# AdaLN adapter and quantised FFN on one core: first loads and VectorE's order in the adapter, casts and carry adds exchanged between engines in the down projection

## The chip, the cores and the metric

The kernel runs on one NeuronCore of a Trainium2 chip. Five engines work side by side, each through its own instructions in order: PE (TensorE, matrix products), DVE (VectorE), ACT (ScalarE), POOL (GpSimd) and SP (SyncE, which here issues nearly all DMA transfers). They meet only at semaphores. The metric is the time of the program on the device in microseconds, the median of the runs.

## The reference

For 16 batches of 512 tokens with 512 features, each with a profile number `itok`:

- adapter: `z = relu(x @ Wd + bd)`, `y = x + z @ Wu + bu`, with the weights of the batch's profile (Wd 512x128, Wu 128x512), then a layer norm over the features with the profile's gain and offset: h;
- FFN on h (512 -> 1536 -> 512): every weight is first quantised to 4 bits in blocks of 32, every activation to 16 bits with one scale over the whole tensor: `gate = q(h @ Wg)`, `up = q(h @ Wu')`, `g = q(gate * q(sigmoid(gate)))`, `o = q(g * up)`, output `x + o @ Wdn`.

The scale over the whole tensor divides the kernel into stages: each must have seen the largest value of all batches before the next can begin.

## The kernel before, in words

**Stages.** The adapter (to 226.28 us of the span, the first matmul of the gate product), the gate product, the up product, and the down projection (from 1176.38 us, its first operation on DVE). PE works in all of them. The FFN products are done with weights and activations split into an upper and a lower f16 part, three matmuls for a product; gate and down use seven block products for a pair of batches where eight would be plain (numbered 1 to 7 in the code).

**Adapter.** A loop over 16 batches b on every engine:

- SP loads `xT` (1 MB, into hT[b]), `wd` (256 KB), `wup` (256 KB), the bias row `bup`, `x_in` (1 MB, four buffers) and `col` (gain, offset). Batch b + 3 is loaded when y_mm(b) is done (line 462 on). The first three batches are issued before the loop, in the order of lines 444 to 461: xT of 0 and 1 with their wd and col, then the bias table, x_in(0), xT(2), wd(2), then the y weights of 0 and 1, x_in(1), col(2), x_in(2) and two of three parts of the gate weights' block table (`load_blocks`). The bias table is split by DVE into three bf16 parts, stored to DRAM (`b_scr`, semaphore bias_out), and a row of it is read back for each batch.
- PE does z_mm(b) (line 1660), y_mm(b) (bias at L1673, product at L1675, into three PSUM banks in turn), transposes(b) (L1683). The order in the loop is z(b + 1), y(b), transposes(b - 1). Before the loop it is z(0), z(1), y(0).
- ACT does relu(b) (L736), norm(b) (L743), evac_h(b) (L751).
- DVE does stats(b) (adds at L1138, bn_stats at L1142, small ones), then the largest value of h of two batches earlier, `reduce_h(b - 2)` (L1170), while POOL computes the reciprocal root `rstd(b)` (L681), then shifts(b) (L1166). PE's y_mm waits for stats' adds to free a bank.
- Beside it the gate weights are prepared: DVE takes block maxima (`block_maxima`, L1062, three parts, one in batch 1 and two in batch 2), makes scales in batches 2 and 3, which go to DRAM and come back spread over partitions with each of six gate units (SP, L387 and L391; 1.5 MB a unit). A unit is quantised by DVE (`unit_quant`, L1098 and L1100, in batches 4 to 8 and 10), summed by POOL (`gate_sums`), its upper part taken by ACT (`gate_upper`), its lower part by DVE one batch later (`gate_lower`, L1115 and L1116). There are two unit buffers; unit d is loaded once gate_lower has freed its buffer (`unit_free`).

**Down projection.** Chunk n (six a pair of batches, 48 in all) of `o` is made so: SP loads the up part (`load_up`, 1 MB, two buffers) and the gate part (0.5 MB); ACT quantises (`quant_up`, L939); DVE multiplies (`quant_o`, L1512); ACT makes the upper part; DVE the lower one. The first pair of batches is done without the seven products ("plain", 48 matmuls a chunk); the upper parts of its chunks 1 to 5 are one cast each, int16 to f16, `cast_o` on ACT (L993), and their lower parts `plain_lower` on DVE. From chunk 6 on the upper is two ACT operations (`upper_o`, L973 and L975) and the lower `lower_o` (L1517). DVE also combines chunks (`combine_o`, L1560) and writes results (`result`, L1569): PSUM times a scale plus x. For pairs 1 to 7 ACT copies PE's partial sums of products 1, 6 and 5 to SBUF (`carry_out`, L988), and POOL adds them to x (`pad`, L710, four a pair: c11, c21, c22, c12) ahead of the four results. The semaphore d_add counts the pads, d_copy the copies.

The order of all of this is written out by hand in each engine's program; no planner is at work.

Of the kernel before, what the change touches and what calls it, by code (L numbers as in the profile page):

```python
# [6 lines left out]
ALU = mybir.AluOpType  # L7
# [3 lines left out]
P = 128  # L11
# [32 lines left out]
XR = 6  # L44
# [3 lines left out]
def adaln_ffn(nc, x, xT, ids, wd_dn, wu_dn, upb, cols, wnat, wtr, wgu, out):  # L48
# [9 lines left out]
    with ExitStack() as ctx:  # L58
# [227 lines left out]
        quant_at = {4: 0, 5: 1, 6: 2, 7: 3, 8: 4, 10: 5}  # L286
        split_at = {b + 1: d for b, d in quant_at.items()}
        unit_load_at = {3: 0, 4: 1, 5: 2, 6: 3, 7: 4, 9: 5}
        unit_free = {2: 1, 3: 2, 4: 3, 5: 5}
# [27 lines left out]
        kinds = ("c11", "c22", "c12", "c21")  # L317
        pads = ("c11", "c21", "c22", "c12")

        def out_count(i, kind):  # L320
# [31 lines left out]
        def _(sp):  # L352
# [45 lines left out]

            def load_wd(b):
                p = profile(b)  # L400
                sp.dma_start(wdn[wd_place(b)], wd_dn[bass.ds(p, 1)].rearrange("a p (k n) -> p (a k) n", n=KB)).then_inc(in_z[wd_place(b)], 16)

            def load_col(b):
                p = profile(b)
                sp.dma_start(col[b % 4], cols[bass.ds(p, 1)].rearrange("a p n -> p (a n)")).then_inc(in_c[b % 4], 16)

            def load_y(b):
                p = profile(b)
                sp.dma_start(wup[b % 2], wu_dn[bass.ds(p, 1)].rearrange("a p n -> p (a n)")).then_inc(in_y[b % 2], 16)
                if b == 0:  # L410
                    sp.wait_ge(bias_out, 16)
                sp.dma_start(bup[b % 2], b_scr[bass.ds(p, 1)].rearrange("a r n -> (a r) n")).then_inc(in_y[b % 2], 16)
# [32 lines left out]
            sp.wait_ge(ids_in, 16)  # L445
            load_wd(0)
            load_col(0)
            load_xT(1)
            load_wd(1)
            load_col(1)  # L450
            sp.wait_ge(bias_ok, 1)
            sp.dma_start(b_scr, bias_part).then_inc(bias_out, 16)
            load_x_in(0)
            load_xT(2)
            load_wd(2)
            load_y(0)
            load_y(1)
            load_x_in(1)
            load_col(2)
            load_x_in(2)  # L460
            load_blocks(0, 0, [0, 1])


            for b in range(B):
                if b + 3 < B:
                    sp.wait_ge(y_done, 4 * b + 4)
                    if b + 3 == 10:
                        sp.wait_ge(scales_ok, 1)
                    if b + 3 == 13:
                        sp.wait_ge(w_val, 6)  # L470
                    if b + 3 == 14:
                        sp.wait_ge(w_lo, 6)
                    load_xT(b + 3)
                    load_wd(b + 3)
                if b + 2 < B:
                    sp.wait_ge(y_done, 4 * b + 4)
                    load_y(b + 2)
                if b + 3 < B:
                    wait(sp, tr_done, 4 * b)
                    load_x_in(b + 3)  # L480
                    wait(sp, h_evac, 4 * b)
                    load_col(b + 3)
                if b == 0:
                    load_blocks(0, 0, [2])
                if b == 3:
                    spill_gate_scales()
                if b in unit_load_at:
                    load_gate_unit(unit_load_at[b])
# [146 lines left out]
        def _(pool):  # L635
# [68 lines left out]
            all_max(om_ok, 1, k("om"), k("oma"), oma_ok)  # L704

            def pad(i, kind):
                q = 4 * i + kinds.index(kind)
                pool.wait_ge(x_moved[q % XR], 32 * (q // XR) + 16)
                pool.wait_ge(d_copy, 6 * (i - 1) + {"c11": 2, "c21": 4, "c22": 6, "c12": 6}[kind])
                nc.gpsimd.tensor_tensor(xr[q % XR], xr[q % XR], carry[kind == "c21"], ALU.add).then_inc(d_add, 1)  # L710

            for i in range(1, B // 2):
                pad(i, "c11")
                pad(i, "c21")
                pad(i, "c22")
                pad(i, "c12")


        @block.scalar
        def _(act):  # L720
# [26 lines left out]
            def evac_h(b, tiles=range(HK)):  # L747
                c = col[b % 4]
                for kt in tiles:
                    act.wait_ge(tr_done, 4 * b + kt + 1)  # L750
                    nc.scalar.activation(hT[b][:, kt, :], psum[:, ptr + kt, :], ACT.Identity,  # L751
                                         scale=c[:, kt:kt + 1], bias=c[:, 4 + kt:5 + kt]).then_inc(h_evac, 1)

            relu(0)
            relu(1)
# [221 lines left out]
            def carry_out(i, n):  # L977

                k_ = (1, 6, 5)[n]
                if n == 0:  # L980
                    wait(act, d_add, 4 * (i - 1))
                if n == 1:
                    wait(act, d_add, 4 * (i - 1) - 2)
                if n == 2:
                    act.wait_ge(d_add, 4 * (i - 1) + 1)
                for g in R2:
                    act.wait_ge(p_done[k_], ready(i, g))
                    nc.scalar.activation(carry[n == 1][:, g, :], x_bank[:, g, :], ACT.Identity, scale=k("cD")).then_inc(d_copy, 1)  # L988

            def cast_o(n):  # L990

                act.wait_ge(e_oq, n + 1)
                nc.scalar.activation(o_both(n)[:, 0, :], uq[n % 3], ACT.Copy).then_inc(e_hi, 1)  # L993

            act.wait_ge(gg_ok, NCH)
            for n in range(2, 9):
                quant_up(n)
                if n < 7:
                    cast_o(n - 1)
            upper_o(6)  # L1000
# [49 lines left out]
        def _(dve):  # L1050
# [122 lines left out]
            for b in range(B - 1):  # L1173
                stats(b)
                if b >= 2:
                    reduce_h(b - 2)
                shifts(b)
                if b == 1:
                    block_maxima(0, 0, 0)
                if b == 2:  # L1180
                    block_maxima(0, 0, 1)
                    block_maxima(0, 0, 2)
                    scales_first(0, 0, 1, 3)
                if b == 3:
                    scales_second(0, 0, 1)
                if b in split_at:
                    gate_lower(split_at[b])
                if b in quant_at:
                    unit_quant(quant_at[b])
            stats(B - 1)  # L1190
            shifts(B - 1)
# [370 lines left out]
            def result(i, kind, parts=(slice(0, 2),)):  # L1562

                q = 4 * i + kinds.index(kind)
                bank, k_ = {"c11": (z_bank, 2), "c22": (y_bank, 7), "c12": (w_bank, 3), "c21": (y_bank, 4)}[kind]
                dve.wait_ge(d_add, 4 * (i - 1) + pads.index(kind) + 1)
                for g in parts:
# [82 lines left out]
        def _(pe):  # L1650
            T = nc.tensor

            def z_mm(b):
# [3 lines left out]
                if b != 1:  # L1657
                    wait(pe, z_act, b)
                for kt in range(HK):
# [33 lines left out]
            z_mm(0)  # L1693
            z_mm(1)
            pe.wait_ge(const_ok, 3)
            y_mm(0)
            for b in range(1, B - 1):
                z_mm(b + 1)
                y_mm(b)
                transposes(b - 1)  # L1700
            y_mm(B - 1)
            transposes(B - 2)
            pe.wait_ge(yn_half_ok, 1)
            transposes(B - 1)
# [28 lines left out]

            pe.wait_ge(w_lo, 1)
            for _ in range(24):
# [191 lines left out]
```

## Time and profile before

| | |
|---|---|
| median of 3 runs | 1639.46 us (1636.64 to 1639.56) |
| profiled execution | 1642.21 us, span 1640.4 us |
| granted PE clock, mean | 0.982 |
| PE busy | 1589.3 us, 97% of the span |
| DVE busy | 1364.4 us, 83% |
| ACT busy | 973.2 us, 59% |
| POOL busy | 208.2 us, 13% |

The span is the time from the first to the last instruction in the profile; the run's own time is a little longer. Busy time of PE is its matmuls; the clock is 1.00 at 2.4 GHz and 0.50 at 1.2 GHz. DMA share is the mean busy share of the core's 16 DMA engines in a stretch, so 1.00 is a stretch in which they are full. Where the views of the profile follow an engine, an idle time stands in brackets with what ended it.

### The profile page before, as it was taken

The numbers are of one execution on the slowest core, as the hardware profiler recorded it, in microseconds if no ns is written. First come the engines' busy times: TensorE is split into PE (matmuls) and PEld (weight loads), VectorE is DVE, ScalarE is ACT, GpSimd is POOL, SyncE is SP. The second block draws the span as 40 slices with busy tenths as digits, with TensorE's granted clock in tenths as the row PEclk, the third lists the DMA queues.
The fourth block names the chain that finished last, engine by engine and source line by source line (L and its number), as shares of the span: only waits on it lengthen the run. The fifth ranks groups of instructions, "written<-read, shape, count | busy, mean of one in ns | idle before, by whom it ended". The sixth has DMA issues, their size and how long they took to land.

```text
span 1640.4 us, 19248 instructions
## 1 busy us (share of the span) xinstructions
PE 1589.3 (97%) x7038; PEld 718.6 (44%) x7038; DVE 1364.4 (83%) x1503; ACT 973.2 (59%) x767; POOL 208.2 (13%) x162
## 2 busy tenths in 40 slices
PE   8878989999999999999999999999998999999999
PEld 3334444444444444444444444444443444444444
DVE  4888888898889987699888888888769989999972
ACT  2555666333333322598878778777587686767630
POOL 0022100000011000041221211100000221322121
PEclk8978999999999999999999999999999999999999
DMA  9698503552556665688877777777797666756611
GB/s 352 232 296 262 200 1 130 205 180 119 190 170 196 207 231 200 242 316 271 273 262 257 264 260 262 258 254 252 275 351 288 236 244 244 282 218 256 243 65 52
DMA packets 111437, 372.96 MB, mean 227 GB/s; under 512 B 12850, under 2 KB 19826, under 8 KB 91906
## 3 DMA queue, kind: packets, MB, share of 16 engines
q1 hardware_dynamic: 102642, 355.23, 62.7%
q10 hardware_dynamic: 8720, 16.78, 2.7%
q8 instruction: 42, 0.69, 0.2%
q14 instruction: 33, 0.27, 0.1%
HBM read 225.60 MB, written 146.37 MB: 227 GB/s over the span
## 4 chain that ended last, share of the span: by engine, by line
PE 80%; DVE 8%; DMA 5%; issue 3%; ACT 3%; POOL 1%; SPq 1%; DVEq 0%; ACTq 0%; POOLq 0%
PE psum L1723 10%; PE psum L1725 10%; PE psum L1724 10%; PE psum L1768 9%; PE psum L1769 9%; PE psum L1770 9%; PE psum L1839 6%; PE psum L1840 6%; PE psum L1841 6%; PE psum L1675 3%; PE psum L1660 2%; DVE wgs L1512 2%; DMA hmem<-s_scr 2%; DMA hmem<-up_scr 2%; POOL hmem L710 1%
## 5 line engine op out<-in xcount | busy, mean ns | idle before, releaser
L1723 PE MATMUL psum<-hmem 128*128 128x512 f16 x768 | 291.1, 379 | 0.0
L1725 PE MATMUL psum<-hmem 128*128 128x512 f16 x768 | 291.1, 379 | 0.0
L1724 PE MATMUL psum<-hmem 128*128 128x512 f16 x768 | 291.1, 379 | 0.0
L1768 PE MATMUL psum<-hmem,wgs 128*128 128x512 f16 x672 | 255.4, 380 | 3.5 <-ACT hmem L799 2.5
L1769 PE MATMUL psum<-hmem,wgs 128*128 128x512 f16 x672 | 255.4, 380 | 0.0
L1770 PE MATMUL psum<-hmem,wgs 128*128 128x512 f16 x672 | 255.3, 380 | 0.0
L1839 PE MATMUL psum<-hmem 128*128 128x512 f16 x532 | 203.1, 382 | 8.4 <-ACT hmem L988 4.4
L1840 PE MATMUL psum<-hmem 128*128 128x512 f16 x532 | 202.9, 381 | 0.0
L1841 PE MATMUL psum<-hmem 128*128 128x512 f16 x532 | 202.7, 381 | 0.0
L1223 DVE CUSTOM_DVE_ANT_0 hmem<-psum,hmem 128x512 f32<-128x512 f32 x192 | 127.6, 687 | 41.6 <-PE psum L1770 38.4
L1415 DVE TENSOR_REDUCE umax<-hmem 128x2048 f32 (+1 forms) x47 | 107.4, 2286 | 44.6 <-ACT wgs L898 39.8
L772 ACT ACTIVATE hmem<-psum 128x2048 f32<-128x2048 f32 x47 | 88.1, 1874 | 76.4 <-PE psum L1725 76.4
L939 ACT ACTIVATE wgs<-hmem,K 128x2048 int16<-128x2048 f32 x48 | 95.3, 1996 | 55.3 <-DMA hmem<-up_scr 29.9
L1245 DVE TENSOR_REDUCE gabs<-hmem 128x1 f32<-128x1024 f32 x96 | 112.6, 1214 | 3.3
L1723 PEld LDWEIGHTS psum<-hmem 128*128 128x128 f16 x768 | 75.2, 98 | 90.9 <-issue 0.5
L1725 PEld LDWEIGHTS psum<-hmem 128*128 128x128 f16 x768 | 75.2, 98 | 90.6
L1724 PEld LDWEIGHTS psum<-hmem 128*128 128x128 f16 x768 | 75.2, 98 | 90.5
L877 ACT ACTIVATE wgs<-hmem,K 128x2048 int16<-128x2048 f32 x48 | 95.5, 1990 | 13.4 <-DVE hmem L1406 7.1
L1768 PEld LDWEIGHTS psum<-hmem,wgs 128*128 128x128 f16 x672 | 65.9, 98 | 85.1 <-issue 4.1
L1770 PEld LDWEIGHTS psum<-hmem,wgs 128*128 128x128 f16 x672 | 65.9, 98 | 79.7 <-issue 0.8
L1769 PEld LDWEIGHTS psum<-hmem,wgs 128*128 128x128 f16 x672 | 65.8, 98 | 79.1 <-issue 0.7
L1560 DVE TENSOR_TENSOR hmem<-hmem 128x2048 f16<-128x2048 f16 x61 | 85.3, 1424 | 15.1 <-PE psum L1841 15.0
(217 smaller groups left out, 2602.7 us busy)
## 6 DMA issues: line engine op xcount, KB each, us to landing
gate_scr<-hmem SPq DMA_DIRECT2D x48, 1024.0 KB, 5.0
hmem<-gate_scr SPq DMA_DIRECT2D x48, 1024.0 KB, 7.3
hmem<-up_scr SPq DMA_DIRECT2D x48, 1024.0 KB, 6.9
up_scr<-hmem SPq DMA_DIRECT2D x47, 1024.0 KB, 4.7
hmem<-xT_in SPq DMA_DIRECT2D x16, 1024.0 KB, 6.7
hmem<-x_in SPq DMA_DIRECT2D x16, 1024.0 KB, 8.0
wgs<-g_scr SPq DMA_DIRECT2D x32, 512.0 KB, 7.5
hmem<-xT_in SPq DMA_DIRECT2D x32, 512.0 KB, 4.8
```

The lines of the kernel that those rows point to most:

```text
L1223: V.tensor_tensor_reduce(view[:, at * S:(at + 1) * S], bank[:, g, :], view[:, copy_at * S:(copy_at + 1) * S], 1.0, 0.0, ALU.add, ALU.max, ...
L1245: V.tensor_reduce(gabs[:, col_:col_ + 1], g_raw[n % 2][:, g, u, :], AX.X, ALU.max, apply_absolute_value=True).then_inc(g_abs, 1)
L1415: V.tensor_reduce(umax[:, bass.ds(n, 1)], raw[h], AX.X, ALU.max, apply_absolute_value=True)
L1723: T.matmul(half[m % 2][:, o, :], hi, ah, start=(kt == 0), stop=False)
L1724: T.matmul(half[m % 2][:, o, :], hi, al, start=False, stop=False)
L1725: last = T.matmul(half[m % 2][:, o, :], lo, ah, start=False, stop=(kt == HK - 1))
L1768: T.matmul(bank[:, g, :], hi, mh, start=first, stop=False, skip_group_check=chained)
L1769: T.matmul(bank[:, g, :], hi, ml, start=False, stop=False, skip_group_check=chained)
L1770: last = T.matmul(bank[:, g, :], lo, mh, start=False, stop=(kt == 1), skip_group_check=chained)
L1839: T.matmul(bank[:, g, :], hi, mh, start=first, stop=False, skip_group_check=chained)
L1840: T.matmul(bank[:, g, :], hi, ml, start=False, stop=False, skip_group_check=chained)
L1841: last = T.matmul(bank[:, g, :], lo, mh, start=False, stop=end, skip_group_check=chained)
```

## The change

Six edits:

1. SP issues the first three batches one after the other (xT, wd, col, wup, x_in), with the parts of the block table after them; the profile number is read once a batch. The store of the bias table and the reads of rows 0 and 1 move to ACT's DMA queue, ahead of relu(0).
2. PE does y_mm(0) ahead of z_mm(1), and z_mm(2) waits for relu(0) only.
3. DVE's block maxima go to batches 0, 1 and 2, those of 1 and 2 between stats and shifts. Where a batch has a gate_lower, that stands between stats and shifts. The reductions of h go by a table, `reduce_at`.
4. PE does 14 filler matmuls ahead of the last transposes.
5. The casts of chunks 1 to 5 are done by POOL.
6. The pads (carry adds) are done by DVE inside `result`, each right ahead of its result; so their order is now that of the results (c11, c22, c12, c21), and carry_out's waits follow it.

```diff
+        reduce_at = {3: (0,), 4: (1,), 9: (2,), 10: (3,), 11: (4,), 12: (5, 6), 13: (7, 8, 9), 14: (10, 11, 12)}
+        results = ("c11", "c22", "c12", "c21")
...
@@ sync @@
+            def load_wup(b, p):
+                sp.dma_start(wup[b % 2], wu_dn[bass.ds(p, 1)].rearrange("a p n -> p (a n)")).then_inc(in_y[b % 2], 16)
 
             def load_y(b):
                 p = profile(b)
-                sp.dma_start(wup[b % 2], wu_dn[bass.ds(p, 1)].rearrange("a p n -> p (a n)")).then_inc(in_y[b % 2], 16)
-                if b == 0:
+                load_wup(b, p)
+                if b == 2:
                     sp.wait_ge(bias_out, 16)
...
             load_xT(0)
             sp.wait_ge(ids_in, 16)
-            load_wd(0)
-            load_col(0)
-            load_xT(1)
-            load_wd(1)
-            load_col(1)
-            sp.wait_ge(bias_ok, 1)
-            sp.dma_start(b_scr, bias_part).then_inc(bias_out, 16)
-            load_x_in(0)
-            load_xT(2)
-            load_wd(2)
-            load_y(0)
-            load_y(1)
-            load_x_in(1)
-            load_col(2)
+            for b in range(3):
+                if b > 0:
+                    load_xT(b)
+                p = profile(b)
+                load_wd(b, p)
+                load_col(b, p)
+                if b < 2:
+                    load_wup(b, p)
+                    load_x_in(b)
+            load_blocks(0, 0, [0])
             load_x_in(2)
-            load_blocks(0, 0, [0, 1])
+            load_blocks(0, 0, [1])
...
@@ gpsimd @@
-            def pad(i, kind):
-                q = 4 * i + kinds.index(kind)
-                pool.wait_ge(x_moved[q % XR], 32 * (q // XR) + 16)
-                pool.wait_ge(d_copy, 6 * (i - 1) + {"c11": 2, "c21": 4, "c22": 6, "c12": 6}[kind])
-                nc.gpsimd.tensor_tensor(xr[q % XR], xr[q % XR], carry[kind == "c21"], ALU.add).then_inc(d_add, 1)
-
-            for i in range(1, B // 2):
-                pad(i, "c11")
-                pad(i, "c21")
-                pad(i, "c22")
-                pad(i, "c12")
+            for n in range(1, 6):
+                pool.wait_ge(e_oq, n + 1)
+                nc.gpsimd.tensor_copy(o_both(n)[:, 0, :], uq[n % 3]).then_inc(e_hi, 1)
...
@@ scalar @@
+            act.wait_ge(ids_in, 16)
+            first_two = [act.value_load(ids_sb[0:1, b:b + 1], min_val=0, max_val=n_prof - 1) for b in range(2)]
+            act.wait_ge(bias_ok, 1)
+            act.dma_start(b_scr, bias_part).then_inc(bias_out, 16)
+            act.wait_ge(bias_out, 16)
+            for b in range(2):
+                act.dma_start(bup[b], b_scr[bass.ds(first_two[b], 1)].rearrange("a r n -> (a r) n")).then_inc(in_y[b], 16)
             relu(0)
...
                 if n == 0:
+                    wait(act, d_add, 4 * (i - 1) - 1)
+                if n == 1:
                     wait(act, d_add, 4 * (i - 1))
-                if n == 1:
-                    wait(act, d_add, 4 * (i - 1) - 2)
...
             for n in range(2, 9):
                 quant_up(n)
-                if n < 7:
-                    cast_o(n - 1)
...
@@ vector @@
             for b in range(B - 1):
                 stats(b)
-                if b >= 2:
-                    reduce_h(b - 2)
+                if b in (1, 2):
+                    block_maxima(0, 0, b)
+                if b in split_at:
+                    gate_lower(split_at[b])
+                elif b in reduce_at:
+                    reduce_h(reduce_at[b][0])
                 shifts(b)
-                if b == 1:
+                if b == 0:
                     block_maxima(0, 0, 0)
                 if b == 2:
-                    block_maxima(0, 0, 1)
-                    block_maxima(0, 0, 2)
                     scales_first(0, 0, 1, 3)
                 if b == 3:
                     scales_second(0, 0, 1)
-                if b in split_at:
-                    gate_lower(split_at[b])
                 if b in quant_at:
                     unit_quant(quant_at[b])
+                for j in reduce_at.get(b, ())[b not in split_at:]:
+                    reduce_h(j)
...
-                dve.wait_ge(d_add, 4 * (i - 1) + pads.index(kind) + 1)
+                done = 4 * (i - 1) + results.index(kind) + 1
+                dve.wait_ge(x_moved[q % XR], 32 * (q // XR) + 16)
+                dve.wait_ge(d_copy, 6 * (i - 1) + {"c11": 2, "c21": 4, "c22": 6, "c12": 6}[kind])
+                V.tensor_tensor(xr[q % XR], xr[q % XR], carry[kind == "c21"], ALU.add).then_inc(d_add, 1)
+                dve.wait_ge(d_add, done)
...
@@ tensor @@
-                    wait(pe, z_act, b)
+                    wait(pe, z_act, 1 if b == 2 else b)
...
             z_mm(0)
-            z_mm(1)
             pe.wait_ge(const_ok, 3)
             y_mm(0)
+            z_mm(1)
...
             transposes(B - 2)
+            pe.wait_ge(w_lo, 1)
+            for _ in range(14):
+                keep_busy(pz, wgs[:, 0, 0:P], wgs[:, 0, 0:S])
             pe.wait_ge(yn_half_ok, 1)
             transposes(B - 1)
```

## Rows read from the trace of the kernel before

**Rows 1.** Busy time by stretch: us, then busy us of PE, PEld, DVE, ACT, POOL (instructions), clock, DMA share, GB/s.

```profile
48.00:84.00 36.00, 27.71 (x86) 12.14 (x84) 29.34 (x54) 17.07 (x25) 3.46 (x4) 0.92 0.71 234
84.00:114.00 30.00, 24.17 (x72) 10.96 (x72) 24.44 (x39) 16.15 (x22) 7.69 (x10) 0.84 1.05 302
114.00:145.00 31.00, 26.09 (x72) 12.57 (x72) 24.40 (x39) 16.37 (x22) 7.67 (x10) 0.80 1.00 281
...
1393.00:1448.00 55.00, 54.66 (x254) 24.47 (x253) 50.59 (x29) 38.90 (x25) 12.56 (x4) 1.00 0.65 248
```

**Rows 2.** Timeline of PE in the adapter: start us, us, engine, line, what, [idle before].

```profile
7.50 7.13 PE L1660 MATMUL psum<-hmem 128*128 128x512 f32 x16 [0.94 <-DMA hmem<-down_w]
17.79 1.00 PE L1673 MATMUL psum<-hmem,ones 3*128 3x512 bf16 x2 [3.16 <-issue]
...
30.70 0.60 PE L1673 MATMUL psum<-hmem,ones 3*128 3x512 bf16 x2
...
35.50 1.91 PE L1683 MATMUL psum<-ident,hmem 128*128 128x128 f32 x16
...
145.73 0.38 PE L1673 MATMUL psum<-hmem,ones 3*128 3x512 bf16 x1 [2.34 <-DVE hmem L1138]
...
173.75 1.52 PE L1660 MATMUL psum<-hmem 128*128 128x512 f32 x3 [1.73 <-DMA hmem<-xT_in]
```

**Rows 3.** The chain that ended last, adapter: start us, us, what.

```profile
50.88 4.40 DVE hmem L1062 x2
...
57.34 0.69 DVE hmem L1138
...
76.08 5.36 DMA hmem<-s_scr
...
129.82 12.74 DMA hmem<-s_scr
...
151.46 3.44 PE psum L1660 x8
...
161.53 3.43 PE psum L1660 x8
```

**Rows 4.** Timeline of DVE over the last two batches of the adapter.

```profile
199.27 1.48 DVE L1138 TENSOR_TENSOR hmem<-psum,hmem 128x512 f32<-128x512 f32 x2 [1.74 <-PE psum L1675]
...
205.26 2.28 DVE L1170 TENSOR_REDUCE hmax<-hmem 128x1 f32<-128x2048 f32 x1
...
207.52 1.28 DVE L1138 TENSOR_TENSOR hmem<-psum,hmem 128x512 f32<-128x512 f32 x2
```

**Rows 5.** Timeline of POOL near 700 and 786 us.

```profile
707.18 2.98 POOL L674 CAST hmem<-hmem 128x1024 f16<-128x1024 f32 x1
...
786.59 1.04 POOL L674 CAST hmem<-hmem 128x1024 f16<-128x1024 f32 x1
```

**Rows 6.** Timeline of DVE in the same place, near 700 us.

```profile
706.83 2.43 DVE L1406 SCALAR_TENSOR_TENSOR wgs<-wgs,K,hmem 128x2048 int16<-128x2048 int16 x1
```

**Rows 7.** Timeline of ACT, plain pair of the down projection.

```profile
1219.78 2.00 ACT L939 ACTIVATE wgs<-hmem,K 128x2048 int16<-128x2048 f32 x1 [0.77 <-DMA hmem<-up_scr]
```

**Rows 8.** Timeline of DVE in the down projection.

```profile
1182.19 2.35 DVE L1512 SCALAR_TENSOR_TENSOR wgs<-wgs,K 128x2048 int16<-128x2048 int16 x1
...
1203.20 1.22 DVE L1584 TENSOR_TENSOR wgs<-wgs 128x2048 f16<-128x2048 int16 x1
...
1394.78 4.44 DVE L1512 SCALAR_TENSOR_TENSOR wgs<-wgs,K 128x2048 int16<-128x2048 int16 x1
```

**Rows 9.** Busy time by stretch in the plain pair, columns as in rows 1.

```profile
1190.00:1200.00 10.00, 10.00 (x48) 4.54 (x47) 8.71 (x6) 8.95 (x6) 0.00 (x0) 1.00 0.91 349
```

**Rows 10.** Groups of instructions: xcount | busy us, mean ns | idle before, releaser.

```profile
L1266 DVE TENSOR_TENSOR hmem<-hmem 128x1024 f32<-128x1024 int16 x32 | 39.1, 1221 | 2.7 <-DVE hmem L1266 1.4
```

**Rows 11.** Waits of DVE and PE, 1340 to 1560 us (four pairs): us in total, times, longest.

```profile
DVE hmem L1569 <- POOL hmem L710: 9.0, 4, 2.3
PE psum L1839 <- DVE hmem L1569: 0.8, 4, 0.3
```

More of the change, by code:

```diff
@@ L397, in profile, with load_wd, load_col @@
                 return sp.value_load(ids_sb[0:1, b:b + 1], min_val=0, max_val=n_prof - 1)
-            def load_wd(b):
-                p = profile(b)
+            def load_wd(b, p):
                 sp.dma_start(wdn[wd_place(b)], wd_dn[bass.ds(p, 1)].rearrange("a p (k n) -> p (a k) n", n=KB)).then_inc(in_z[wd_place(b)], 16)
-            def load_col(b):
-                p = profile(b)
+            def load_col(b, p):
                 sp.dma_start(col[b % 4], cols[bass.ds(p, 1)].rearrange("a p n -> p (a n)")).then_inc(in_c[b % 4], 16)
+            def load_wup(b, p):
+                sp.dma_start(wup[b % 2], wu_dn[bass.ds(p, 1)].rearrange("a p n -> p (a n)")).then_inc(in_y[b % 2], 16)
             def load_y(b):
                 p = profile(b)
-                sp.dma_start(wup[b % 2], wu_dn[bass.ds(p, 1)].rearrange("a p n -> p (a n)")).then_inc(in_y[b % 2], 16)
-                if b == 0:
+                load_wup(b, p)
+                if b == 2:
                     sp.wait_ge(bias_out, 16)
@@ L473, in _ @@
                     load_xT(b + 3)
-                    load_wd(b + 3)
+                    p = profile(b + 3)
+                    load_wd(b + 3, p)
                 if b + 2 < B:
@@ L481, in _ @@
                     wait(sp, h_evac, 4 * b)
-                    load_col(b + 3)
+                    load_col(b + 3, p)
                 if b == 0:
@@ L988, in carry_out @@
                     nc.scalar.activation(carry[n == 1][:, g, :], x_bank[:, g, :], ACT.Identity, scale=k("cD")).then_inc(d_copy, 1)
-            def cast_o(n):
-                act.wait_ge(e_oq, n + 1)
-                nc.scalar.activation(o_both(n)[:, 0, :], uq[n % 3], ACT.Copy).then_inc(e_hi, 1)
             act.wait_ge(gg_ok, NCH)
@@ L1732, in ffn @@
                     pair_of_batches(i)
-            pe.wait_ge(w_lo, 1)
             for _ in range(24):
```

## The prediction

> **What bounds the kernel now.** I read the page first, then busy time cut into stretches, then the chain that ended last, and then the timelines of single engines wherever the chain left PE. In the steady parts PE is the bound: over one pair of the down projection it is busy 54.66 of 55 us [rows 1]. PE idles in two places, and the change works in both.
>
> The adapter is the first. Left to itself PE needs 10.07 us a batch (161.53 less 151.46) [rows 3], yet the stretches 48:84, 84:114 and 114:145 show it idle 8.3, 5.8 and 4.9 us, part of the rest at the 1.2 GHz level (clock 0.92, 0.84, 0.80), while DVE has 24 to 29 us of work in each [rows 1]. The chain says what holds it. First DVE itself: two block maxima of batch 2 (4.40 us) lie between one batch's sums and the next one's. Then the loads of the gate units (5.36, 12.74 us) that unit_quant waits for [rows 3]. In 84:145 the DMA share is 1.05 and 1.00 [rows 1]: the 16 DMA engines are full, which DVE can't help.
>
> The second is the start of the down projection, where ACT waits for up_scr loads [rows 7].
>
> **The change, part by part.** I follow the first add of a batch on DVE, its "start".
>
> *First loads, and y_mm(0) ahead of z_mm(1).* PE does z(0) and z(1) from 7.50 to 14.63, idles 3.16 us, and starts y(0) at 17.79; y(1) starts at 30.70 [rows 2]. That is 12.91 us for y(0) and z(2), which cost 4.8 (30.70 to 35.50, the transposes) and 3.4 at the high clock [rows 2, 3]: 4.7 us too long, from the low level. With the change y(0) follows its relu. z(0) ends about 11.1; the table load and relu take about 2.2, so PE idles 2.3 instead of 3.16 us and z(1) only changes place. That saves 0.8 us for certain. The low level decides the rest: after an idle time of 2.34 us (145.73) the clock fell for about 3 us, after 1.73 us (173.75) it did not [rows 2]. At worst the low stretch is as long as before (saving 0.8), at best there is none (5.5). I take a short one: **-2.5**. The loads come in time: what y(0) needs is now behind 1.5 MB instead of more than 4 MB. The three bias transfers move to ACT's queue, ahead of relu(0); they cost ACT's sequencer some 4 us of waiting, which z(0) covers, because relu(0) can't start before 11.1 anyhow. Without that cover relu(0) is later by what bias_out lacks.
>
> The Trainium skill bears on this move ("DMA: Bandwidth & Descriptors", "Queues, rings and completion order"): each DMA engine takes turns among the queues by packets, so ACT's small transfers need not wait behind SP's megabytes. By that rule y(0) can start at 13.4; were it one line in order, y(0) would start some microseconds later and most of the 2.5 us would go. No row of before has a load on ACT's queue in this place.
>
> *DVE even over batches 0 to 3.* One block maximum moves to batch 0 and one to batch 1, both of which have room, and reduce_h(0) moves to batch 3. In batch 2 what lies between the last bn_stats and the next start shrinks by 2.2 (reduce) and 2.2 (one maximum of the 4.40 [rows 3]). Start 3 is at 57.34 [rows 3]; at PE's own pace after y(1) (30.70, some 1.7 to its first sum, and twice 10.07) it would be 52.5: **-4.8**, for with 4.4 us less DVE is just on time. Batch 3 then runs at the high clock: 1.8 us less until its scales are done (stats, reduce, shift and scales are 10.1 us of DVE work against 11.9 shown). Together: -2.5 - 4.8 - 1.8 = **-9.1** when the first gate unit is issued; bounds -7.4 and -12.1.
>
> *Batches 4 to 9.* gate_lower takes the place of reduce_h between stats and shifts, so each unit buffer comes free 2.3 us earlier, and the reductions go to batches 9 to 14. If DMA sets the pace, that gives nothing: the same bytes need the same 61 us at a share of 1 [rows 1]. If latency does, each of the two rounds through a buffer is 2.3 us shorter: -4.7. The share of 1.0 speaks for the first end, but the 12.74 us for one unit include batch loads queued around it [rows 3], and those could end after it. I take **-2**.
>
> *Batches 12 to 15, the bill.* The postponed reductions (2.2 us each) are now 2, 3 and 3 in batches 12, 13 and 14, where PE had set the pace. Start 14 (199.27) had 1.74 us of idle before it, start 15 (207.52) none [rows 4]. Batch 12 ends 0.4 us late. Batch 13 adds two, 4.4 less 1.74 idle: start 14 is 2.5 late, partly made good by adds that no longer wait. Batch 14 adds two more: start 15 is 2.0 + 4.4 = 6.4 late. After it nothing is left to hide it: shifts, the two last reductions and the maximum of 15 follow each other on DVE. **+6.2**, bounds +5 and +7. The 14 fillers before the last transposes run in a wait; DVE's own reductions cover those transposes, so they bring 0 and cost at most 1 if they run at the low level.
>
> Adapter: -9.1 - 2 + 6.2 = **-4.9**.
>
> *Five casts to GpSimd.* ACT is rid of them and can do quant_up earlier, but what quant_up waits for is an up_scr load (1219.78) [rows 7] from a full DMA: a share of 0.91 in 1190:1200 is its slack, so at best -0.9 [rows 9]. Against it: a cast of 128x1024 alone takes 1.04 us, so one of 128x2048 about 2.1, and while DVE ran a two-input operation (706.83 to 709.26) the cast begun at 707.18 took 2.98, until just 0.95 after that operation's end [rows 5, 6]. The two exclude each other. Chunks 1 to 5 took DVE from 1182.19 to 1204.4 [rows 8], 4.4 us a chunk; quant_o 2.3, plain_lower 1.15 and a cast 2.1 in turn are 5.55: lower(5) ends 7.5 us later. Most is absorbed, since the uppers of chunk 6 on had waited for DMA; passing quant_up(8), upper_o(6), upper_o(7) and quant_up(9) I get 2.3 us at chunk 9, on which PE waits near 1241. **+2.3**, bounds -0.9 and +4.
>
> The Trainium skill states this as a rule ("SBUF — State Buffer", "SBUF: two separate sides"): VectorE with two SBUF inputs and a GpSimd operation reading SBUF hold a shared port pair by turns, for whole instructions. The rows of the cast agree. By the rule this term is +2.3; without it, the term would be -0.9.
>
> *The pads, from GpSimd to VectorE, 4 a pair.* Not in the change's title, but 28 adds of 128x1024 f32. One costs DVE 1.22 by the nearest row, 4.9 a pair [rows 10]. DVE is at 50.59 of 55 [rows 1], so this would make it the bound. But the same exclusion is paid back: quant_o at 1394.78 took 4.44 beside a pad, against 2.35 without [rows 8]; three such places in a pair are stretched by 5.2 together. So DVE stays near 50.3. The wait of DVE for the pad (9.0 us in four pairs) goes, and with it PE's wait for that result, 0.8 in four pairs [rows 11]: -1 over all. In the first pair PE stands 3.7 us near 1280 behind a stretched DVE and a carry copy; -1.0 there. **-2.0**, bounds 0 and -4; what goes wrong if DVE is the bound is a rival below. The carry copies now wait for DVE's adds; those are done 14 us or more before.
>
> Sum: -4.9 + 2.3 - 2.0 = **-4.6**. The profiled execution took 1642.21 (span 1640.4), so one like it 1637.6; it lies 2.75 over the median of 1639.46, so a median of **1634.9**.
>
> **Rivals.** A measurement here tells a change from none at about 0.2%, 3.3 us.
>
> (A) The forecast, 1632 to 1636.2: 0.42.
>
> (B) Latency rules the gate units and the head runs at the high clock: -12.1 - 4.7 + 6.2 = -10.6 in the adapter, -10.3 in all, 1629.2. For it: DVE and PE both idle for each unit. Against: DMA share 1.0. 0.16.
>
> (C) The adapter gives back what it gains: head -7.4, nothing in the units, tail +7, and the casts cost +4 against -2: +1.6, near 1641 to 1638 with halves of this. For it: start 15 had no idle. 0.27.
>
> (D) The other side: pads make VectorE the bound of every steady pair. If the stretched operations are not GpSimd's doing, DVE's work is 50.6 + 4.9 = 55.5, and with the 2.2 us in which it must wait for PE 57.7 against 55.05: +2.6 in each of five pairs, +13. With the rest of the sum (-2.6 without the pads' -2.0) that is +10.4, 1650; half of it, 1643 to 1645. It decides from 5.2 us of stretch less than 2.5. Against it is the 4.44 us row. 0.15.
>
> The change surely does what it says; that it shows nothing is (C). Faster: A and B, and less a part of A's edge, 0.56; same 0.28; slower 0.16. Range: 1628.5 to 1643 takes in B and the near half of D.
>
> **What would show it.** Right: y(0) starts near 13.4, start 3 near 50, the first gate unit is issued 9 us earlier; in the unit stretch DMA share stays at 1; start 15 has no idle and the gate phase begins about 5 us earlier; plain_lower of chunk 5 ends near 1207 (by the new origin), with DVE operations of twice their length beside the casts; in a pair no quant_o of 4.4, a period still of 55.0. Wrong: DVE over 54 of 55 us in a pair; a relu(0) after 13.5; a unit stretch shorter by more than 3 us, which makes it B.

## The result: 0.5% slower, not 0.3% faster

The changed kernel takes 1646.73 us (median of 16 executions, 1641.29 to 1650.47) against 1637.18 us for the kernel before (16 executions, 1633.88 to 1639.56). The ratio is 1.0054, 95% interval 1.0044 to 1.0064: slower by 9.5 us. Forecast were 1634.9, which is 4.6 us less than the first median of 1639.46; the measured time is above the end of the range at 1643. The profiled execution took 1647.48 us (span 1645.7). In the fences below all times of the changed kernel are on its own axis. "Start b" is the first add of batch b on DVE, as in the prediction. One execution of a variant (rstd3_on_act) took 2415 us at a granted clock of 0.642 and is left out of its median.

The first reading is busy time by stretch (columns as in [rows 1]) for the changed kernel:

```profile
48.00:84.00 36.00, 26.93 (x82) 12.72 (x81) 22.76 (x45) 15.67 (x23) 3.45 (x4) 0.81 0.63 212
84.00:114.00 30.00, 24.89 (x77) 11.46 (x75) 21.75 (x39) 17.01 (x24) 9.50 (x10) 0.89 1.05 330
114.00:145.00 31.00, 22.11 (x72) 10.30 (x72) 20.64 (x38) 16.03 (x22) 9.81 (x11) 0.92 0.96 276
...
1393.00:1448.00 55.00, 55.00 (x256) 24.83 (x255) 50.89 (x34) 39.30 (x26) 0.00 (x0) 1.00 0.66 249
```

Against [rows 1] DVE has lost 6.6 us of work in 48:84, as meant, and yet PE is no busier (26.93 against 27.71) and the clock of the stretch fell from 0.92 to 0.81. Something else makes both wait. In the steady pair PE is now busy all 55.00 us, and DVE does 50.89: it did not become the bound.

What makes them wait is read from the timeline of GpSimd (POOL) around batch 3; L645 is the all-reduce of the gate scales, L681 the 1/sqrt ("rstd") of one batch:

```profile
48.07 1.01 POOL L681 TENSOR_TENSOR hmem<-hmem 128x4 f32<-128x4 f32 x1 [9.06 <-DVE hmem L1151]
57.33 0.38 POOL L645 PARTITION_ALL_REDUCE K<-K  x1 [8.25 <-issue]
68.03 1.05 POOL L681 TENSOR_TENSOR hmem<-hmem 128x4 f32<-128x4 f32 x1 [10.33 <-issue]
```

Twice GpSimd stands still with its input there. The all-reduce starts 8.25 us after the operation before it, although its input is there at 52.34 (DVE L1067, below). The rstd of batch 3 starts 10.33 us after the all-reduce, although its input is there at 58.18 (ACT's norm of the batch before, which it waits for too, ended at 53.2). GpSimd's timeline of the kernel before has the same two operations, and there both run at once when DVE delivers (the inputs end at 57.42 and 64.55):

```profile
57.56 0.38 POOL L645 PARTITION_ALL_REDUCE K<-K  x1 [7.86 <-DVE K L1076]
64.80 1.05 POOL L681 TENSOR_TENSOR hmem<-hmem 128x4 f32<-128x4 f32 x1 [6.86 <-DVE hmem L1160]
```

VectorE's own lateness hid whatever GpSimd needed. Nor is it the all-reduce that is still at work: at the end of the adapter of that kernel one runs from 222.85 to 223.23, and DVE goes on with its result at 223.27. The timelines of DVE and of PE in the changed kernel show who pays:

```profile
51.99 0.35 DVE L1067 TENSOR_REDUCE K<-hmem 128x1 f32<-128x192 f32 x1
...
58.02 0.16 DVE L1151 SCALAR_TENSOR_TENSOR hmem<-hmem 128x4 f32<-128x4 f32 x1
58.10 2.28 DVE L1161 TENSOR_REDUCE hmax<-hmem 128x1 f32<-128x2048 f32 x1
69.12 0.16 DVE L1157 SCALAR_TENSOR_TENSOR hmem<-hmem 128x4 f32<-128x4 f32 x1 [8.74 <-POOL hmem L681]
```

```profile
72.32 0.60 PE L1670 MATMUL psum<-hmem,ones 3*128 3x512 bf16 x1 [9.07 <-DVE hmem L1129]
72.85 3.78 PE L1672 MATMUL psum<-hmem 128*128 128x512 f32 x4
```

Start 3 had come at 52.26 instead of 57.34 [rows 3], 5.1 us earlier (the prediction had it near 50). Start 4 came at 71.58 instead of 69.11, and the first gate unit was issued at 73.80 instead of 71.94. The gain turned into a loss inside one batch, and PE, idle for 9.07 us, came back at the low level (granted clock 0.50 from 66 to 72; four matmuls of y in 3.78 us against 1.98).

The second reading is the end of the adapter, DVE again, to be held beside [rows 4]:

```profile
202.27 1.28 DVE L1129 TENSOR_TENSOR hmem<-psum,hmem 128x512 f32<-128x512 f32 x2
...
210.36 4.47 DVE L1161 TENSOR_REDUCE hmax<-hmem 128x1 f32<-128x2048 f32 x2
214.75 1.28 DVE L1129 TENSOR_TENSOR hmem<-psum,hmem 128x512 f32<-128x512 f32 x2
218.13 0.69 DVE L1129 TENSOR_TENSOR hmem<-psum,hmem 128x512 f32<-128x512 f32 x1 [1.51 <-PE psum L1672]
```

Start 14 had 1.74 us of idle before it and has none; start 15 comes at 214.75 instead of 207.52 with three reductions ahead of it, and now waits for PE as well, which had gone idle and fallen to the low level. From start 12 (179.12 before, 179.33 after) to the last shift (214.55, 223.46) is 35.4 us before and 44.1 after. The gate phase's first product moves from 226.28 to 235.19, in both kernels 11.73 us after that shift: the whole tail's loss is made before it.

One execution is a weak yardstick for a few us here: the first add of batch 1 lay between 29.2 and 34.8 in the profiled executions of this study, with the same head or nearly so. The experiments are therefore judged by medians, and the traces only for what waited for what.

### The profile page after: what moved, and what is told of

Read it like the earlier page. It is cut to its first block, busy times and chain, and to the rows that moved or that the text cites. A ratio compares the mean times of both kernels' runs of the same rounds, so it can differ in the third digit from the quotient of the medians.

```text
span 1645.7 us, 19226 instructions
## 1 busy us (share of the span) xinstructions
PE 1587.0 (96%) x7052; PEld 719.1 (44%) x7052; DVE 1372.4 (83%) x1531; ACT 962.4 (58%) x762; POOL 146.4 (9%) x139
## 4 chain that ended last, share of the span: by engine, by line
PE 81%; DVE 6%; DMA 4%; ACT 3%; issue 2%; SPq 1%; POOL 1%; ACTq 0%; DVEq 0%; POOLq 0%
PE psum L1723 9%; PE psum L1725 9%; PE psum L1724 9%; PE psum L1767 9%; PE psum L1768 9%; PE psum L1769 9%; PE psum L1838 8%; PE psum L1840 8%; PE psum L1839 8%; PE psum L1672 2%; DMA hmem<-s_scr 2%; PE psum L1657 1%; DVE hmax L1161 1%; DMA hmem<-up_scr 1%; SPq L393 1%
## 5 line engine op out<-in xcount | busy, mean ns | idle before, releaser
L875 ACT ACTIVATE wgs<-hmem,K 128x2048 int16<-128x2048 f32 x48 | 95.5, 1990 | 13.4 <-DVE hmem L1399 6.9
L878 ACT ACTIVATE wgs<-wgs,K 128x2048 f32<-128x2048 int16 x48 | 96.1, 2002 | 1.6
```

## The experiments

The kernel before had a median of 1637.2 to 1637.6 in every comparison.

**Which half loses.** Two kernels: the adapter's edits alone, the down projection's edits alone.

```
adapter_alone: edits 1 to 4: reduce_at, the loads, ACT's bias, DVE's loop, PE's order and fillers
down_alone:    edits 5 and 6: results, POOL's casts, ACT's waits, the pad in DVE's result()
```

> The kernel before with the adapter's edits alone (first loads, bias on ACT's queue, y(0) ahead of z(1), block maxima and reductions moved, fillers); the down projection as before. Theory 1, the loss sits in the adapter: in the trace of the changed kernel the first quant_h of the gate phase is 8.9 us late and the down projection starts 7.2 us late. So 7 to 9 us over the kernel before, the whole loss or more, near 1645. Theory 2, the loss sits in the casts, and the adapter only looks late because the profiled execution was a slow one of its kind: within 3 us of the kernel before.

> The kernel before with the down projection's edits alone (five casts on GpSimd, pads on VectorE). Theory 1: the down projection lasted 1.9 us less in the profiled execution after, so 0 to 2 us under the kernel before, 1635 to 1637. Theory 2: 4 to 7 us over it, 1641 to 1644.

Measured: the adapter alone 1647.76 us (ratio 1.0072, 1.0053 to 1.009), the down edits alone 1633.69 (0.9980, 0.9971 to 0.999). The adapter carries the whole loss, +10.4, and the down projection wins 3.7. Theory 1 is right on where the loss sits, but both sizes lie beyond its figures (7 to 9 over, 0 to 2 under). GpSimd's timeline in the adapter-alone kernel shows the same hole:

```profile
56.77 0.38 POOL L644 PARTITION_ALL_REDUCE K<-K  x1 [7.67 <-issue]
67.74 1.05 POOL L680 TENSOR_TENSOR hmem<-hmem 128x4 f32<-128x4 f32 x1 [10.59 <-issue]
```

**Is it the first all-reduce that is dear, or each?**

```diff
             pool.wait_ge(const_ok, 4)
+            nc.gpsimd.partition_all_reduce(k("sall0"), nhalf[:, 0:1], P, RMAX).then_inc(const_ok, 1)
+            pool.wait_ge(const_ok, 5)
```

> The changed kernel with one more partition all-reduce on GpSimd at its very start, over a constant column, into the place that the first real one overwrites. Theory 1, the first all-reduce of a program costs GpSimd some 5 us ahead of it and 10 us behind it, and the change has taken away the VectorE work that covered that: the real one starts at 52.4 instead of 57.3, rstd of batch 3 at 58 instead of 68.0, the first add of batch 4 near 66 instead of 71.6, the first gate unit's load is issued 4 to 5 us earlier; the time falls by 3 to 5 us against the changed kernel, if the unit loads keep it. Theory 2, every all-reduce costs that, or GpSimd waits for something that the loads hold up: the dead time around the real one stays, rstd of batch 3 still near 68, and the time is that of the changed kernel within 2 us.

Measured: 1647.61 us, the changed kernel's time. GpSimd's timeline of this kernel (L685 is the extra all-reduce):

```profile
20.53 0.38 POOL L685 PARTITION_ALL_REDUCE K<-hmem  x1 [9.65 <-issue]
30.31 1.05 POOL L681 TENSOR_TENSOR hmem<-hmem 128x4 f32<-128x4 f32 x1 [9.40 <-issue]
...
58.29 0.38 POOL L645 PARTITION_ALL_REDUCE K<-K  x1 [7.55 <-issue]
69.69 1.05 POOL L681 TENSOR_TENSOR hmem<-hmem 128x4 f32<-128x4 f32 x1 [11.03 <-issue]
```

My theory of a first-use cost fell: theory 2 holds. Each passage from ordinary operations to an all-reduce (9.65, 7.55 us) and each passage back (9.40, 11.03) has its dead time; warming up only buys a second pair. The Trainium skill has a cost of this kind ("GPSIMD Engine Reference", "Instruction dispatch"): the first call to freshly loaded code pays for the load, 5.95 us as it measured, with no instruction visible in the profile. The rows agree that nothing is visible; they are longer, and they come at every change of kind. Whether it is the same cost no run shows.

**Do the loads lengthen it?** In the kernel before the DMA share was 0.00 between 56 and 62, and the return took at most 6.9 us. Here the next batches' loads are held until that rstd is done.

```diff
+                    if b == 3:
+                        sp.wait_ge(rstd_ok, 4)
                     load_xT(b + 3)
```

> The changed kernel with one wait more on the load queue: the loads of the round after batch 3 (3 MB around 58 to 64) wait for rstd of batch 3. In the kernel before, the DMA share was 0.00 from 56 to 62, and rstd ran 6.9 us after the all-reduce's end; in the changed one the share was 1.05 from 58 to 64 and it took 10.3 us. Theory 1, GpSimd's code for the next kind of operation comes over the same DMA engines and is slowed by full ones: with them idle rstd starts 7 us or less after the all-reduce, at 64.6 or before, instead of 68.0. Theory 2, the return takes 10 us whatever the loads do: rstd starts near 68. Either way the loads come late, and the time itself need not fall.

Measured: 1648.06 us; rstd of batch 3 started 7.42 us after the all-reduce. GpSimd's timeline, then two stretches of busy time of this kernel, in which the DMA share (last but one) is 0.00:

```profile
59.73 0.38 POOL L647 PARTITION_ALL_REDUCE K<-K  x1 [7.68 <-issue]
67.52 1.05 POOL L683 TENSOR_TENSOR hmem<-hmem 128x4 f32<-128x4 f32 x1 [7.42 <-issue]
```

```profile
60.00:62.00 2.00, 2.00 (x6) 0.81 (x5) 1.93 (x7) 1.53 (x3) 0.10 (x1) 1.00 0.00 0
64.00:66.00 2.00, 2.00 (x5) 0.68 (x5) 0.00 (x0) 0.00 (x0) 0.00 (x0) 1.00 0.00 0
```

With idle DMA engines the return takes 7.4 us here; in the five returns of the other traces in which the next input was there early and loads ran beside it, it took 9.4 to 11.0. So it seems slower by 2 to 4 us beside loads, as in theory 1, though on one trace with idle engines, and "7 or less" was missed by 0.4. That code travels over those engines is not shown, and this trace speaks against it: between 60.1 and 67.5 it has no DMA packet of any queue, those for instructions included. What GpSimd does in that time stays open.

**Taking the head off GpSimd.** 1/sqrt of batch 3 alone goes to a square root on ACT and a reciprocal on DVE.

```diff
             for b in range(B):
-                rstd(b)
+                if b != 3:
+                    rstd(b)
...
+                if b == 3:
+                    act.wait_ge(var_ok, b + 1)
+                    nc.scalar.activation(rr[b % 2], ve[b % 2], ACT.Sqrt).then_inc(rstd_ok, 1)
                 norm(b)
...
                 dve.wait_ge(rstd_ok, b + 1)
+                if b == 3:
+                    link(V.reciprocal(rr[s], rr[s]))
```

> The changed kernel with 1/sqrt of batch 3's variance taken from GpSimd: a square root on ScalarE and a reciprocal on VectorE; the all-reduce of the scales stays on GpSimd in its place. Theory 1, GpSimd is dead for some 10 us behind each all-reduce and the head waits for that: the shift of batch 3 starts at 60 to 61 instead of 69.1, the first add of batch 4 near 63 instead of 71.6, the first gate unit's load is issued 7 to 8 us earlier; rstd of batch 4 is then ready about when GpSimd is back, near 68. The time falls by 3 to 8 us against the changed kernel. Theory 2, something else holds batch 4 (a load, ScalarE's order): the shift is early, the first add of batch 4 stays over 69, and the time is the same within 2 us.

> The kernel before with batch 3's rstd off GpSimd, nothing else. Theory 1, in the kernel before GpSimd's return behind the all-reduce was covered, since VectorE came to the shift of batch 3 only after its own reduction at 66.67: no change within 2 us. Theory 2, the square root route is quicker in itself, and its gain in the changed kernel is no sign of GpSimd: 4 us or more under the kernel before.

Measured: in the changed kernel 1637.21 us, 9.5 less than without and a little more than the 3 to 8 expected; in the kernel before 1638.60 (ratio 1.0003, 0.9992 to 1.0014), nothing. So the hole costs the changed kernel some 9.5 us, and it costs the kernel before nothing, because it is covered there. In the trace of the changed kernel with this mend, start 4 comes 10.7 us after start 3 (60.34 less 49.65), where it came 19.3 us after it (71.58 less 52.26). The first unit is issued at 62.98, 10.8 us earlier, of which 2.6 are a head that ran earlier in this execution (start 1 at 29.24 against 31.85). GpSimd's timeline:

```profile
55.18 0.38 POOL L645 PARTITION_ALL_REDUCE K<-K  x1 [8.71 <-issue]
66.35 1.06 POOL L681 TENSOR_TENSOR hmem<-hmem 128x4 f32<-128x4 f32 x1 [10.78 <-DVE hmem L1155]
```

The dead time into the all-reduce is still there (8.71 us, its input at 49.73), and nobody waits for it. The next operation, rstd of batch 4, runs at once when its input comes (66.25): what the return takes is covered again, as in the kernel before.

**The postponed reductions.**

```diff
-        reduce_at = {3: (0,), 4: (1,), 9: (2,), 10: (3,), 11: (4,), 12: (5, 6), 13: (7, 8, 9), 14: (10, 11, 12)}
+        reduce_at = {b: (b - 3,) if b < 14 else (11, 12) for b in range(3, 15)}
```

> The changed kernel with the reductions of hT spread again: each of the batches 3 to 13 takes the one of three batches earlier, batch 14 the two left over, where the changed kernel has 2, 3 and 3 in batches 12 to 14. Theory 1, the tail's bill is these reductions and the unit stretch is set by the loads: the first add of batch 15 returns from 214.8 to 208 or 209, and the kernel gains 5 to 7 us against the changed one. Theory 2, the units had needed VectorE free in batches 5 to 8: the unit stretch is longer by 2 us for each round through a buffer, and the gain is 2 us or less.

> The changed kernel with both mends: batch 3's rstd off GpSimd, and the reductions spread from batch 3 to 14. If the two losses are independent, the gains add up: 6 us from the spread reductions and what the rstd edit alone gives, so 1632 to 1637, at or under the kernel before. If the unit stretch, full of loads, sets the adapter's end whatever is done ahead of it, it is the spread kernel's time within 2 us, 1640.

Measured: spread alone 1640.51 us (1.0019, 1.0006 to 1.0033), 6.2 under the changed kernel; both mends 1629.86 (0.9941, 0.9928 to 0.9953, of 5 executions), 16.9 under it and 7.7 under the kernel before, a little better than the 1632 to 1637 expected. The gains 6.2 and 9.5 add up (15.7 of 16.9), so the two losses are separate. Against down_alone (1633.69) the adapter's edits, so mended, are worth about 3.8 us. DVE in the spread kernel:

```profile
202.69 1.48 DVE L1129 TENSOR_TENSOR hmem<-psum,hmem 128x512 f32<-128x512 f32 x2 [1.74 <-PE psum L1672]
...
210.94 2.28 DVE L1161 TENSOR_REDUCE hmax<-hmem 128x1 f32<-128x2048 f32 x1
213.13 1.28 DVE L1129 TENSOR_TENSOR hmem<-psum,hmem 128x512 f32<-128x512 f32 x2
```

The 1.74 us of idle is back ahead of start 14. Start 15 stayed at 213.1 rather than the 208 to 209 expected, mostly because this execution's head ran 3 us late (start 1 at 34.72 against 31.85); from start 12 to the last shift it took 38.9 us, against 44.1 bunched and 35.4 before. And the postponement bought nothing where it was meant to: from the first unit's issue to the sixth's are 84.0 us before, 80.4 in the changed kernel and 80.3 with the reductions back in batches 5 to 8.

**The two halves of the down edits.**

```
casts_alone: POOL casts chunks 1 to 5, pads stay on POOL
pads_alone:  DVE does the pads, casts stay on ACT
```

> The kernel before with the five casts on GpSimd alone, the pads left on GpSimd too. The down edits together gave -3.7 us (1633.7 against 1637.4). Theory 1, as predicted: the casts cost (+2.3, the port's turns; the last plain_lower was 5.5 us later in the trace of the changed kernel), and the pads on VectorE are worth the rest and more: 0.5 to 3 us over the kernel before. Theory 2, what VectorE loses beside the casts is absorbed by the later chunks, which wait for loads: within 1 us of the kernel before or faster.

> The kernel before with the pads alone on VectorE (the casts stay on ScalarE). Theory 1, the parts of the down projection add up: the two together gave -3.7 and the casts alone +0.9 (within the noise), so the pads give -3 to -5, 1632.5 to 1634.5, more than the -2.0 predicted, with a steady pair at 55.0 in which PE is busy all of it. Theory 2, the gain of the two together needs both (GpSimd free of pads while it casts): the pads alone give 0 to -2.

Measured: casts 1638.42 us (1.0004, 0.9991 to 1.0016), pads 1633.57 (0.9980, 0.9971 to 0.9989); theory 2 for the casts, theory 1 for the pads. The pads are the whole gain, -3.9; the casts are +0.9 within an interval that holds zero. In the changed kernel's GpSimd and DVE timelines the casts look as predicted:

```profile
1205.98 2.82 POOL L707 CAST hmem<-wgs 128x2048 f16<-128x2048 int16 x1 [2.21 <-DVE wgs L1505]
```

```profile
1195.74 2.88 DVE L1581 TENSOR_TENSOR hmem<-wgs,hmem 128x2048 f16<-128x2048 int16 x1 [1.78 <-POOL hmem L707]
...
1205.84 1.21 DVE L1581 TENSOR_TENSOR hmem<-wgs,hmem 128x2048 f16<-128x2048 int16 x1
1206.97 3.97 DVE L1505 SCALAR_TENSOR_TENSOR wgs<-hmem,K,wgs 128x2048 int16<-128x2048 int16 x1
...
1215.90 1.21 DVE L1581 TENSOR_TENSOR wgs<-wgs 128x2048 f16<-128x2048 int16 x1
```

A quant_o beside a cast takes 3.97 instead of 2.34, a chunk 5.03 us instead of 4.4, and the last plain_lower is 5.5 us later counted from the first operation of the projection (1217.1 less 1183.5, against 1204.4 less 1176.4). By the median nearly all of it is absorbed; chunks that wait for loads are the likely place. The waits of PE in the down projection, first the kernel before and then pads_alone, show what the pads paid:

```profile
PE psum L1839 <- ACT hmem L988: 4.4, 5, 3.7
PE psum L1839 <- DVE hmem L1560: 3.0, 1, 3.0
PE psum L1839 <- DVE hmem L1578: 1.9, 1, 1.9
PE psum L1805 <- DVE hmem L1539: 1.7, 1, 1.7
PE psum L1839 <- DVE hmem L1569: 1.0, 5, 0.3
```

```profile
PE psum L1832 <- DVE hmem L1549: 3.0, 1, 3.0
PE psum L1832 <- ACT hmem L977: 2.8, 1, 2.8
PE psum L1832 <- DVE hmem L1571: 1.9, 1, 1.9
PE psum L1798 <- DVE hmem L1528: 1.8, 1, 1.8
```

The wait for results in the pairs (1.0 in all) is gone and that for the carry copies fell from 4.4 to 2.8: 2.5 us together. The projection itself, from its first operation to the end, took 464.0 us before and 459.9 here; the remaining 1.6 us I can't place.

**Two smaller pieces, on the mended kernel.** z(1) back ahead of y(0), and the 14 fillers left out.

> The mended kernel (reductions spread, rstd of batch 3 off GpSimd) with z(1) put back ahead of y(0) on PE. In it PE idles 4.27 us ahead of y(0), which starts at 15.72 when its bias rows land. Theory 1, z(1)'s operands (behind x_in(0) in the load queue) land by then or little later: z(1) fills the idle time and y(1) starts up to 3.4 us sooner than 29.1; the time falls by 1 to 3 us. Theory 2, they land after 16: y(0) is put off by 2 us or more, and the time rises or stays.

> The mended kernel without the 14 fillers ahead of the last transposes (they run 208.34 to 211.5 there). Theory 1, they bring nothing: the transposes of batch 15 wait for VectorE anyhow; within 1.5 us. Theory 2, they keep the clock up: without them the last transposes and the first gate products run at the low level longer, 2 to 3 us more.

Measured: 1631.15 us and 1631.26, against 1629.86 for the mended kernel; the ranges overlap (1628.1 to 1637.74, 1624.74 to 1633.04, 1625.45 to 1629.97), so the medians tell no edit from none. The ratios to the kernel before (0.9970, 0.9960 to 0.9980; 0.9966, 0.9954 to 0.9978; against 0.9941, 0.9928 to 0.9953) put both a little behind the mended kernel, which has only 5 executions: a few us for either edit can't be excluded. PE's timeline of the kernel with z(1) first:

```profile
14.83 3.67 PE L1663 MATMUL psum<-hmem 128*128 128x512 f32 x8 [1.66 <-DMA hmem<-down_w]
18.43 0.60 PE L1676 MATMUL psum<-hmem,ones 3*128 3x512 bf16 x2
```

z(1)'s weights did land before 16, but z(1) ended after it, and y(0) came at 18.43 instead of 15.72. Start 1 was even earlier, as theory 1 had it (29.80 against 30.88), and still the time did not fall. PE's timeline of the kernel without fillers:

```profile
199.34 3.63 PE L1678 MATMUL psum<-hmem 128*128 128x512 f32 x4
202.76 2.00 PE L1686 MATMUL psum<-ident,hmem 128*128 128x128 f32 x16
208.60 2.54 PE L1686 MATMUL psum<-ident,hmem 128*128 128x128 f32 x16 [3.83 <-ACT hmem L735]
```

The last transposes take 2.54 us after an idle 3.83, against 1.91 with the fillers: by these rows the fillers save 0.6 us.

## Why the prediction was wrong, by its own steps

*First loads and y(0) ahead of z(1), -2.5.* Missed. PE's timeline of the changed kernel:

```profile
7.85 3.67 PE L1657 MATMUL psum<-hmem 128*128 128x512 f32 x8 [1.29 <-DMA hmem<-down_w]
16.09 1.00 PE L1670 MATMUL psum<-hmem,ones 3*128 3x512 bf16 x2 [4.57 <-DMA hmem<-b_scr]
...
30.09 0.60 PE L1670 MATMUL psum<-hmem,ones 3*128 3x512 bf16 x2
```

y(0) waits for its bias rows. ACT issued the store of the 24 KB table at 6.15 and could issue the loads behind it at 11.12; they landed at 16.0: 4.9 us for each of two small transfers in a row, beside full DMA engines (share 1.04 and 1.06). I had written that they "come in time" and that relu(0) is the end of the wait; relu(0) was indeed there (13.21, within the 13.5), the rows were not. y(1) moved from 30.70 to 30.09: 0.6 us instead of 2.5. The rule that small transfers on ACT's queue need not wait behind SP's megabytes did not give y(0) at 13.4. In the kernel before SP issued the same store at 7.26, and it had landed by 11.22, when the first row was read: ACT's queue was no quicker.

*DVE even over batches 0 to 3, -4.8 and -1.8.* The first term was right at its place: from start 1 to start 3 are 20.4 us instead of 24.9, 4.5 of the 4.8. The step that failed is the next, that batch 3 then runs 1.8 us quicker until its scales are done. It counted DVE's work and PE's clock and took GpSimd's part at the price of its two instructions, 0.38 and 1.0 us. GpSimd was the resource that the change ran into: -9.1 at the first unit became +1.9, an error of 11 us and the largest. Was it to be seen? The profile before had an all-reduce and an rstd with 7 us before each, both "waiting for DVE"; a wait that ends with DVE bounds the other's readiness from above only, and I took it for zero.

*Batches 4 to 9, -2.* Undersized. The stretch between first and sixth unit became 3.6 us shorter in the profiled pair, and over 3 us was named as the sign of B. The other traces say the same: the five with the old order have 82.6 to 86.6 us, the nine with the new one 79.4 to 81.8. So this term is about -4, near the -4.7 that it would be if latency ruled, though the DMA share is 1.05 and 0.96 in the two slices above. "DMA sets it" was not right in full; B's other half, the head, failed. The spread kernel shows that the reductions had nothing to do with it, which leaves gate_lower's earlier place; no run has that alone.

*The bill of batches 12 to 15, +6.2, bounds +5 and +7.* The mechanism was right, start 15 without idle included, the size too small: +8.7 by the trace. Counted from start 12, start 15 is 7.0 us late where 6.4 was written. The rest, 1.7 us, is PE's: it idles for DVE's two late starts, falls to the low level, and y(15) then holds DVE in turn (1.51 us at 218.13, 0.41 at 219.84). Spread again, the median gives 6.2 back.

*Five casts, +2.3, bounds -0.9 and +4.* Measured +0.9, not told from zero. The exclusion is as the cast's rows said (that cast ends 0.90 after DVE's operation, not 0.95). Five chunks at 5.55 instead of 4.4 are 5.8 us, not the 7.5 written; 5.5 was measured. The absorption was larger than I allowed.

*Pads on VectorE, -2.0, bounds 0 and -4.* Measured -3.9, right in sign, its size at the edge of the bounds. What the trace can show of the mechanism agrees: no quant_o of 4.4 any more, DVE at 50.9 and not 55, PE busy all of each steady pair; 1.6 of the 4.1 us are not placed. Rival D is refuted.

Of the rivals, C ("the adapter gives back what it gains") named the place, but its price, +1.6, knew only the tail's half of it. None had the head's: a slower GpSimd stood in no case. The sum by measured terms is: adapter +10.4, down -3.7, together +6.7 where +9.5 was measured; with an interval of 3 us to either side on the first these agree.

## What to carry to other kernels

- Before an engine is relieved, list who else must deliver to the same point, and ask how early each could have: a wait that ends on engine A says nothing about B's readiness except that it was no later. In this kernel a cross-partition reduction on GpSimd took it away for some 8 us before and 7 to 11 us after. Where nobody awaited anything of GpSimd's in that time, it cost nothing.
- Work that is postponed must land where there is idle time for all of it. Here one reduction of 2.2 us fitted into each batch (1.74 us of idle ahead of start 14), and three did not: 8.7 us more from start 12 to the last shift, and 3.5 us more when spread.
- When a change has parts, run them apart: this one was worth -3.9 (pads), 0 (casts) and +10.4 (adapter), and with two places mended the whole ran at 0.9941 of the kernel before.

## What the runs showed of the hardware that was not expected

- GpSimd between an ordinary operation and an all-reduce: 7.55 to 9.65 us without a row, and back again 7.42 us with the DMA engines idle (one trace), 9.40 to 11.03 beside loads.
- Two small transfers on ACT's queue, a store of 24 KB and behind it two loads of 3 KB, took 4.82 us and (the pair) 4.88 us from issue to landing with a DMA share over 1.
- In the ten traces without GpSimd's pads its operation on the identity matrix near the start waits 9.1 to 9.9 us for nothing visible (it starts at 10.1 to 11.0); in the four with them it waits 0.49 (1.56). No other engine waits for it there, and its cause stays open.
